# 60-row score matmuls, ScalarE biases with a GpSimd mask, and denominators accumulated by the exponentials

## The diff under test

In the first attention the score matmuls take 60 rows of one half in place of 128, `kstk` has one slot for a pair of heads, and the zero fills are gone. A's 512-column matmul becomes two of 256 columns. B's and A's halves are issued in turn, A's on the partitions that B's do not use, and both PSUM waits stand ahead of the group. The query and key biases move from VectorE, which also multiplied the mask in, to ScalarE (chunk 10 of each batch); the mask is one more GpSimd operation of 128x512. In the second attention the ones matmuls go; each exponential accumulates its sum (`accum_out`), VectorE inverts 16 sums a row in place of 256 elements, copies the numerators, and multiplies by the inverses after the transpose, ahead of the rounding.

```diff
         qstk = m.sb("qstk", [P, U, H0 // 2, D], BF16)
-        kstk = m.sb("kstk", [P, U, H0, D], BF16)
+        kstk = m.sb("kstk", [P, U, H0 // 2, D], BF16)
         nm = m.sb("nm", [P, 2, 2, H0])
...
+        def rows_of(e):
+            return slice(HALF * e, HALF * e + ROWS + MAXROWS + MASKROWS)
+        def chunk(c):
+            q, k = c // 4, c % 4
+            return q // 2, 1 - q % 2, k
...
                 for e, r0, r1, r2 in halves:
-                    for w, dst in ((0, qstk[r1:r2, b.u]), (1, kstk[r1:r2, b.u, e::2, :])):
+                    for w, dst in ((0, qstk[r1:r2, b.u]), (1, kstk[r1:r2, b.u])):
                         sp.dma_start(dst, maskrows[b.j, w].unsqueeze(1).broadcast_to([r2 - r1, H0 // 2, D]))\
...
                     pool.wait_ge(parts_moved, b.after(1, -1))
+                if isinstance(b.t, int) and b.j == 0:
+                    pool.wait_ge(first_mask_spread, 16)
+                if isinstance(b.t, int) and b.j == U - 1:
+                    pool.wait_ge(mask_spread, 16)
+                nc.gpsimd.tensor_tensor(qk[:, v, :].rearrange("p (w t) -> p w t", w=2),
+                                        qk[:, v, :].rearrange("p (w t) -> p w t", w=2),
+                                        mask_all[:, bass.ds(b.j, 1), :].broadcast_to([P, 2, D]), ALU.mult).then_inc(qk_masked, 1)
+                pool.wait_ge(qk_masked, b.after(1, 1))
                 flat = [p[:, v].rearrange("p w t -> p (w t)") for p in (hi, mid, lo)]
...
             nc.scalar.activation(mcol[:].rearrange("p s b -> p (s b)"), psV[:, 0:2 * NB], ACT.Copy).then_inc(mcol_ready, 1)
-            def fill_stacks(u):
-                for stk in (kstk, qstk):
-                    flat = stk[:, u].rearrange("p h t -> p (h t)").bitcast(F32).rearrange("p (n t) -> p n t", t=2 * D)
-                    last = nc.scalar.activation(flat, zeros[:].unsqueeze(1).broadcast_to(list(flat.shape)), ACT.Copy)
-                last.then_inc(zeroed, 1)
-            act.wait_ge(zeros_made, 1)
-            for u in range(U // 2):
-                fill_stacks(u)
...
             last.then_inc(maskrows_made, 1)
-            for u in range(U // 2, U):
-                fill_stacks(u)
             act.sem_inc(b_exp, EXP_FREE)
...
+            def bias_qk(b):
+                v = b.u % 2
+                act.wait_ge(qk_proj, b.after(1, 1))
+                if not (isinstance(b.t, int) and b.j < 2):
+                    act.wait_ge(parts_ready, b.after(1, -1))
+                for w, bias in ((0, bq), (1, bk)):
+                    last = nc.scalar.activation(qk[:, v, w * D:w * D + D], psQK[:, w, :], ACT.Identity, bias=bias[:, 0:1])
+                last.then_inc(qk_biased, 1)
...
                         read_max(b.ahead(1))
+                    if c == 10 and not b.ahead(4).known_past(NB):
+                        bias_qk(b.ahead(4))
                     if c == 4 and not (isinstance(b.t, int) and b.j == 0):
...
+            for u in range(U):
+                bias_qk(Batch(0, u))
             write_max(Batch(0, 0))
...
-            def bias_qk(b):
-                v = b.u % 2
-                dve.wait_ge(qk_proj, b.after(1, 1))
-                if not (isinstance(b.t, int) and b.j < 2):
-                    dve.wait_ge(parts_ready, b.after(1, -1))
-                for w, bias in ((0, bq), (1, bk)):
-                    last = nc.vector.scalar_tensor_tensor(qk[:, v, w * D:w * D + D], psQK[:, w, :], bias[:, 0:1],
-                                                          mask_all[:, b.j, :], ALU.add, ALU.mult)
-                last.then_inc(qk_biased, 1)
...
                     dve.wait_ge(a_scores, b.after(16, c + 1))
-                    h = 2 * (c % 8)
-                    nc.vector.tensor_reduce(nm[:, v, c // 8, h:h + 2], psA[c % 2][:], AX.X, ALU.max, negate=True)\
-                        .then_inc(a_max, 1)
+                    tt, e, k = chunk(c)
+                    nc.vector.tensor_reduce(nm[:, v, tt, 4 * k + e:4 * k + e + 3:2], psA[c % 2][:], AX.X, ALU.max,
+                                            negate=True).then_inc(a_max, 1)
...
+            def a_half(b, c, x):
+                tt, e, k = chunk(c)
+                r, p = rows_of(e), 2 * k + x
+                done = nc.tensor.matmul(psA[c % 2][:, x, :], qstk[r, b.u, p, tt * P:tt * P + P], kstk[r, b.u, p, :],
+                                        start=True, stop=True)
+                if x:
+                    done.then_inc(a_scores, 1)
...
                     pe.wait_ge(a_max, b.after(16, c - 1))
-                tt, p = c // 8, c % 8
-                nc.tensor.matmul(psA[c % 2][:], qstk[:, b.u, p, tt * P:tt * P + P], kstk[:, b.u, 2 * p:2 * p + 2, :],
-                                 start=True, stop=True).then_inc(a_scores, 1)
+                for x in range(2):
+                    a_half(b, c, x)
...
-            def b_chunk(b, c):
+            def b_and_a(b, c, n2):
...
                 pe.wait_ge(b_exp, b.after(16, c - 1 + EXP_FREE))
+                if n2:
+                    if c == 0:
+                        pe.wait_ge(stack_loaded[n2.u], n2.t * 128 + 128)
+                    pe.wait_ge(a_max, n2.after(16, c - 1))
                 h = head(c)
+                r = rows_of(h % 2)
                 for st in range(2):
-                    last = nc.tensor.matmul(psB[c % 2][:, st, :], kstk[:, b.u, h, st * P:st * P + P],
-                                            qstk[:, b.u, h // 2, :], start=True, stop=True)
-                last.then_inc(b_scores, 1)
+                    done = nc.tensor.matmul(psB[c % 2][:, st, :], kstk[r, b.u, h // 2, st * P:st * P + P],
+                                            qstk[r, b.u, h // 2, :], start=True, stop=True)
+                    if st:
+                        done.then_inc(b_scores, 1)
+                    if n2:
+                        a_half(n2, c, st)
...
         vpad = m.sb("vpad", [P, U, H1, 32])
-        onespad = m.sb("onespad", [P, 2, 32])
+        den = m.sb("den", [P, 2, H1])
         S = m.sb("S", [P, 2, H1, P])
...
         ET = m.sb("ET", [P, H1, P])
-        rden, oT = m.sb("rden", [P, KT, P]), m.sb("oT", [P, KT, P])
+        rden, oT = m.sb("rden", [P, 2, H1]), m.sb("oT", [P, KT, P])
+        o = m.sb("o", [P, 2, D])
         omax, so, rso = (m.sb(n, [P, 2]) for n in ("omax", "so", "rso"))
...
                         act.wait_ge(e_T, b.after(4, -4))
+                        act.wait_ge(den_inv, b.after(1, -1))
                 for h in range(4 * c, 4 * c + 4):
-                    last = nc.scalar.activation(E[:, v, h, :], S[:, v, h, :], ACT.Exp, bias=nmax[:, v, h:h + 1])
+                    last = nc.scalar.activation(E[:, v, h, :], S[:, v, h, :], ACT.Exp, bias=nmax[:, v, h:h + 1],
+                                                accum_out=den[:, v, h:h + 1])
                 if c == 3:
...
-            def normalise(b):
+            def collect(b):
+                v = b.u % 2
+                dve.wait_ge(exp_done, b.after(1, 1))
+                nc.vector.reciprocal(rden[:, v, :], den[:, v, :]).then_inc(den_inv, 1)
                 dve.wait_ge(av_done, b.after(2, AV_FREE + 2))
-                nc.vector.reciprocal(rden[:], psND[:, 1]).then_inc(den_inv, 1)
-                dve.wait_ge(den_inv, b.after(1, 1))
                 if not known_first(b, 1):
                     dve.wait_ge(o_T, b.after(1, 0))
-                nc.vector.tensor_tensor(oT[:], psND[:, 0], rden[:], ALU.mult).then_inc(o_ready, 1)
+                nc.vector.tensor_copy(oT[:], psN).then_inc(o_ready, 1)
...
                 dve.wait_ge(o_T, b.after(1, 1))
-                nc.vector.tensor_reduce(omax[:, v:v + 1], psO, AX.X, ALU.max, apply_absolute_value=True).then_inc(o_step, 1)
-                dve.wait_ge(o_step, b.after(5, 1))
+                dve.wait_ge(den_inv, b.after(1, 1))
+                nc.vector.tensor_tensor(o[:, v, :].rearrange("p (h d) -> p h d", d=HD1),
+                                        psO.rearrange("p (h d) -> p h d", d=HD1),
+                                        rden[:, v, :].unsqueeze(2).broadcast_to([P, H1, HD1]), ALU.mult).then_inc(o_step, 1)
+                dve.wait_ge(o_step, b.after(6, 1))
+                nc.vector.tensor_reduce(omax[:, v:v + 1], o[:, v, :], AX.X, ALU.max, apply_absolute_value=True)\
+                    .then_inc(o_step, 1)
+                dve.wait_ge(o_step, b.after(6, 2))
                 nc.vector.tensor_scalar(so[:, v:v + 1], omax[:, v:v + 1], 1.0 / 127.0, QEPS, ALU.mult, ALU.max)\
                     .then_inc(o_step, 1)
-                dve.wait_ge(o_step, b.after(5, 2))
+                dve.wait_ge(o_step, b.after(6, 3))
                 nc.vector.reciprocal(rso[:, v:v + 1], so[:, v:v + 1]).then_inc(o_step, 1)
-                dve.wait_ge(o_step, b.after(5, 3))
-                nc.vector.tensor_scalar(oround[:], psO, rso[:, v:v + 1], ROUND, ALU.mult, ALU.add).then_inc(o_step, 1)
-                dve.wait_ge(o_step, b.after(5, 4))
+                dve.wait_ge(o_step, b.after(6, 4))
```

(47 more changed lines are left out.)

## The program it belongs to

```python
# layer 0: D = 256 queries and keys, head width 8
q = einsum('oc,bct->bot', Wq, target) + bq[None, :, None]
k = einsum('oc,bcs->bos', Wk, source) + bk[None, :, None]
dot = einsum('bhdt,bhds->bhts', q, k) / sqrt(8)
mask = target_mask[:, :, :, None] * source_mask[:, :, None, :]
dot = mask * dot - (1.0 - mask) * NEG
amap = softmax(dot, axis=-1) * mask
out = einsum('bhts,bhds->bhdt', amap, v)
# layer 1: 128 queries and keys, head width 16, 8-bit linear layers around it
scores = einsum('bhnd,bhld->bhnl', q, k) * inv_sqrt_d + mask[:, None]
attn = softmax(scores, axis=-1)
o = einsum('bhnl,bhld->bhnd', attn, v)
return _w8a8_linear(o, wo, bo)        # rounds o to 8 bits by its row maximum
```

## Baseline

| | |
|---|---|
| median of three runs | 1137.92 us |
| the profiled execution | 1142.25 us, span 1140.3 us |
| mean granted TensorE clock | 0.865 |
| busy: TensorE matmul, weight load | 834.9 us (73%), 579.6 us (51%) |
| busy: VectorE | 797.2 us (70%) |
| busy: ScalarE | 545.4 us (48%) |
| busy: GpSimd | 510.1 us (45%) |

### Its profile

How to read it: one execution, slowest core, us unless ns; L and a number is a source line. 1 busy time by engine, 2 the same in 40 slices (tenths; PEclk the granted TensorE clock), 3 DMA queues, 4 the chain that set the end, 5 groups by cost and what they waited for, 6 DMA issues and landing times. The chain is left out here.

```text
span 1140.3 us, 22153 instructions
## 1 busy us (share of the span) xinstructions
PE 834.9 (73%) x6402; PEld 579.6 (51%) x6403; DVE 797.2 (70%) x1995; ACT 545.4 (48%) x1224; POOL 510.1 (45%) x593
## 2 busy tenths in 40 slices
PE   2699999999772866701578999865329999999940
PEld 1234444443271654401246665545318999999930
DVE  7887788887258211237878898846796878888848
ACT  6045566666622533314256666641125656565522
POOL 5624244440013777732314344312145666667634
PEclk9589999999955999955899999975559999999985
DMA  6945646652061333341000000001922222222339
GB/s 233 184 108 109 134 111 132 134 119 53 3 217 36 99 101 101 105 158 42 7 15 22 14 14 14 0 2 61 420 120 70 91 88 90 90 83 97 83 103 302
DMA packets 107014, 113.04 MB, mean 99 GB/s; under 512 B 10704, under 2 KB 97632, under 8 KB 106208
## 3 DMA queue, kind: packets, MB, share of 16 engines
q1 hardware_dynamic: 91056, 76.46, 24.3%
q0 software_dynamic: 12288, 33.57, 9.6%
q10 hardware_dynamic: 3616, 2.36, 1.0%
HBM read 76.12 MB, written 36.24 MB: 99 GB/s over the span
## 5 line engine op out<-in xcount | busy, mean ns | idle before, releaser
L552 DVE TENSOR_REDUCE a_nm<-a_psA 128x2 f32<-128x512 f32 x256 | 168.0, 686 | 45.6 <-PE a_psA L654 43.1
L496 ACT ACTIVATE a_E<-a_psB 128x512 f32<-128x512 f32 x256 | 145.1, 597 | 95.7 <-PE a_psB L672 72.8
L1855 PEld LDWEIGHTS L_t_psG<-L_t_xT,L_t_wtile 128*128 128x128 f32 x1280 | 153.5, 193 | 14.1 <-issue 12.0
L1855 PE MATMUL L_t_psG<-L_t_xT,L_t_wtile 128*128 128x128 f32 x1280 | 159.1, 278 | 2.0 <-ACT L_t_xT L1683 1.9
L1653 POOL DMA_INDIRECT L_results<-L_t_y,L_target x128 | 127.4, 995 | 73.3 <-DVE L_t_y L1810 54.0
L1647 POOL DMA_INDIRECT L_t_x<-L_normed,L_source x128 | 124.6, 974 | 56.1 <-PE L_t_psX L1843 24.8
L654 PE MATMUL a_psA<-a_kstk,a_qstk 128*128 128x512 bf16 x256 | 105.6, 415 | 14.3 <-DMA a_kstk<-a_stack 10.8
L892 POOL TENSOR_TENSOR a_kexp<-a_kT,a_headmask 128x1024 f32<-128x1024 f32 x32 | 60.0, 1897 | 114.8 <-DVE a_kT L1064 114.8
L672 PE MATMUL a_psB<-a_qstk,a_kstk 128*128 128x256 bf16 x512 | 99.6, 279 | 4.5 <-ACT a_E L496 3.7
L1710 ACT ACTIVATE L_t_wtile<-L_wup 128x1024 f32 x80 | 83.6, 1046 | 23.1 <-issue 14.2
L1878 PE MATMUL L_t_psY<-L_wdown,L_t_h 128*128 x320 | 82.6, 381 | 1.6 <-DVE L_t_y L1810 1.1
(11 more groups left out here) (247 smaller groups left out, 1711.5 us busy)
## 6 DMA issues: line engine op xcount, KB each, us to landing
L_c_rows<-L_results SPq DMA_DIRECT2D x24, 512.0 KB, 4.7
a_stack<-a_hi SPq DMA_DIRECT2D x32, 192.0 KB, 2.5
a_qstk<-a_stack SPq DMA_DIRECT2D x32, 192.0 KB
a_kstk<-a_stack SPq DMA_DIRECT2D x32, 192.0 KB
a_stack<-a_mid SPq DMA_DIRECT2D x32, 128.0 KB, 2.2
L_normed<-L_r_xn SPq DMA_DIRECT2D x2, 2048.0 KB, 8.3
L_wdown<-in_L_down SPq DMA_DIRECT2D x1, 4096.0 KB, 35.0
L_wup<-in_L_up SPq DMA_DIRECT2D x1, 3072.0 KB, 15.8
```

The source lines that it names most:

```text
L496: nc.scalar.activation(E[:, c % 8], psB[c % 2][:], ACT.Exp, scale=SCALE0).then_inc(b_exp, 1)
L552: nc.vector.tensor_reduce(nm[:, v, c // 8, h:h + 2], psA[c % 2][:], AX.X, ALU.max, negate=True)\
L1855: last = nc.tensor.matmul(psG[b.u][:, f * P:f * P + P], wtile[:, b.u % 2, k, f * P:f * P + P], xT[:, b.u % 2, k, :], start=(k == 0), stop= ...
```

## Expected

The prediction took both attentions to be bound by TensorE at nearly full clock, VectorE next. Gains of 27 us (first attention), 2 (zero fills) and 12 (second attention) summed to 41 us, giving 1097 us, range 1070 to 1124.

## On the chip

The edit cost 2.9% of the run time.

The changed kernel takes 1175.76 us, median of four runs (1169.52 to 1177.91), against 1139.03 us for the kernel before in the same comparison: a ratio of 1.0288, 95% interval 1.0263 to 1.0312. It is 2.9% slower: 37 us by the two medians, 33 us by the ratio. The profiled execution of the changed kernel is the fastest of its four, with a span of 1167.8 us.

The account below looks back on a forecast made before the run.

Parts of the forecast that it names:

- ScalarE and GpSimd have room for the bias and the mask: First attention: ScalarE and GpSimd, at 9.8 and 5.2 us of work a batch, can take over bias and mask.
- a gain of 2 us there from the zero fills: Start of the kernel: dropping the zero fills brings perhaps 2 us.
- the first attention is bound by TensorE's work: First attention: TensorE sets 15.4 us a batch; with less work 13.6 us, 1.8 us less in 15 batches, 27 us.
- the waits for VectorE and ScalarE: First attention: two-buffer handoffs stay and the joint wait lets either engine delay the other's scores, so 13.6 us, not 11.7.
- the halves run side by side: First attention: B and A score pieces on different partition halves overlap, up to 3.3 us a batch off TensorE; otherwise some 1122 us.
- The rival, a fall of the clock: Both attentions: thinner matmul stream halves TensorE's clock, some 2 us more a batch, about 1170 us; slower by over 1%: 0.05.
- The second attention, 12 us: Second attention: TensorE loses the ones matmuls, 0.8 us a batch in 15 batches, 12 us; accumulating costs 0.15 us per exponential.

## Looking back

### Why the prediction was wrong

The forecast was 1097 us, faster by 41; the kernel came out at 1175.76 us against 1139.03, slower by 37, outside the range of 1070 to 1124. Most of it was to come from the first attention, where TensorE's score matmuls take half the rows.

- **"ScalarE and GpSimd have room for the bias and the mask": this step failed, and it is the main cause.** GpSimd was busy 27 of 80 us, which says nothing of where its work lies. The new mask operation (1.27 us) and ScalarE's bias, which comes later than VectorE's did, lie on the chain from the projection of a later batch's queries and keys over GpSimd, which splits these first and then the row maxima of the next batch, to TensorE's transposes of those maxima. It grew from 9.2 to 11.7 us, and before the change TensorE began the transposes 0.15 to 0.9 us after GpSimd had finished in nine of ten batches, where 0.15 us is what the hand-over takes. After it TensorE stood still 1.6 to 2.8 us in every batch, 24.9 of 180 us. With bias and mask put back on VectorE and everything else left as changed the kernel took 1130.1 us, 45.6 us less than the changed one; leaving out the mask operation alone gave 1139.0 us. At the start the same operation, once for each of the four first batches, delays the first addition to the output by some 9 us (91.7 us without it, 100.4 with it); 4.2 us of them are there by the first transposes (54.0 and 58.2 us), and no run takes the rest apart. The forecast had a gain of 2 us there from the zero fills: with bias and mask on VectorE the first addition came at 91.5 us without the fills and at 90.3 with them, so no gain is seen.
- **That the first attention is bound by TensorE's work, so that work taken off shortens the batch from 15.4 to 13.6 us: wrong, and the second step that failed.** The 15.4 us came from a count of matmul records, some of which are missing from the trace; the batches of the kernel before lie 14.65 us apart, so even 13.6 us would have been 16 us in all and not 27. TensorE was busy 76.7 of 80 us at full clock, but the 60-row matmuls with the biases on VectorE took 14.41 us a batch against 14.49 with 128 rows, and the kernel 1130.1 against 1130.6 us. TensorE's busy time fell (152 of 180 us against 172) and became waiting, of which 11.3 us for the stacked q and k to arrive by DMA, 10.3 for VectorE's maxima and 4.6 for ScalarE's exponentials. With the four transfers of mask rows a batch taken out as well, the wait for the stacks fell to 0.5 us, the batch to 13.52 us and the kernel to 1117.5 us. The forecast named the waits for VectorE and ScalarE, and not that for the stacks.
- **That the halves run side by side: right.** The score matmuls that feed ScalarE (B) and those that feed VectorE (A) lie on different partitions. Two of each took 0.22 us of TensorE's order (207.90 to 208.12 us), against 0.44 us for the same work before (206.32 to 206.76 us). The Trainium skill's page "TensorE: Matmul & The Clock Gate" (section "Why this matters for your kernels") says that matmuls of few rows placed in distinct row groups run concurrently; the trace agrees, with starts at most 0.01 us apart.
- **The rival, a fall of the clock: named at a small chance, and it came, but as a companion.** From 100 to 280 us the clock was at the half level for 54.6 us, in a stretch of 3.4 to 6.8 us about once a batch, against 4.3 us before. The forecast had 1170 us for such a fall in both attentions, 2 us a batch; the measured time is near it by luck, as the first attention's batch grew by 1.8 us, of which the long chain makes 1.5 us with 128-row matmuls and hardly a fall of the clock, and the second attention's batch shrank. It needed both parts: 60-row matmuls with bias and mask on VectorE, that is without the long chain, had 9.3 us at the half level, the long chain with 128-row matmuls 6.8 us. The long chain cost 30.1 us with 128 rows (1130.6 to 1160.7) and 45.6 us with 60 rows (1130.1 to 1175.8). In the profiled executions the same two differences are 30.4 and 38.7 us, so what the 60 rows add to the chain's cost is 8 to 15 us. That it is the clock's is argued, not shown: the kernels with 60-row matmuls also wait for ScalarE's and VectorE's buffers together, ahead of each group, and that was not tried apart.
- **The second attention, 12 us: right.** Its part alone brought 12 us (ratio 0.9897), by 10.91 us a batch in place of 11.75. Reading the sum that an exponential accumulates took 0.19 us where 0.15 was put. ScalarE was then busy 102 of 130 us, under TensorE's 110 but no longer under VectorE's 101, and the batch did not suffer from it.

So the measured slowdown is a gain of 12 us in the second attention and a loss of some 46 us in the first, which the move of bias and mask to ScalarE and GpSimd made. The 60-row matmuls brought nothing by themselves; 30 us of the loss come with 128-row matmuls too, and the rest only with both together.

### What to carry to other kernels

An engine's idle time is no room where its work lies on a chain: before moving an operation there, follow the chain from its input to the engine that waits for its end, and look at how long before that use the result was ready. Compare that distance with the one where the engine is known to wait: here both were 0.15 us in the tightest batches, so there was next to no slack, and of the 2.5 us added to the chain 1.5 us with 128-row matmuls and 2.1 with 60-row ones were paid in every batch, and more at the start, where four batches go through it one behind the other. When work comes off the busiest engine, look for the chains that end just behind it (here the transfers of the stacks), since here they, and not the next engine's busy time, set the new pace.

### What the runs showed of the hardware

- In the kernel with 60-row matmuls the granted clock went to the half level at 200.7 us, in the second of two stops of TensorE (1.3 us up to 198.0 us and 1.6 us up to 201.2 us), and at 221.2 us, 1.1 us behind the end of a stop of 2.7 us. In the kernel with 128-row matmuls and the same long chain eight stops of 1.0 to 2.2 us in 180 us left it at the full level but for 6.8 us. The Trainium skill's page "TensorE: Matmul & The Clock Gate" (section "What's actually happening") says that the gate follows how busy the engine has been of late. The kernels are in line with it: TensorE was busy 144 of 180 us in the one that lost the clock for 54.6 us, and 158 of 180 us in the other; the 60-row kernel with bias and mask on VectorE lies between them (152 us busy, 9.3 us at the half level).
- A sum accumulated by an exponential costs a separate instruction of 0.19 us and leaves the exponential of 128x128 at 0.39 us.
- VectorE's reciprocal took 1.76 us for 256 elements a row out of PSUM and 0.24 us for 16 out of SBUF, where a multiplication of 256 took 0.42 us.
